# First layer of a graph network: messages added to their rows in HBM by accumulating scatters, in place of a sort by source and a second sum

## The diff under test

The sort by source goes, and with it the masks, running counts and products of the first stage and the whole third stage. Instead, four copies ("lanes") of a table of 6400 rows of 256 numbers are cleared in HBM from a tile of zeros. The scatter of each block of the second stage adds its rows to the table at the source's row, block j of a group to lane j, and waits until the addition before it in the same lane has landed. Two edges of one block with the same source would be two additions to one row in one transfer, so equal sources are merged ahead of it: the block's sources are loaded a second time as a row that is broadcast to all partitions, a weighted comparison of sources (a 128 x 128 matrix, VectorE) replaces the identity in the product that turned the one-hots, and each edge thereby gets the sum over all edges of its source; a second comparison finds those that have an earlier equal, and they go to spare rows behind the table. In the node stage GpSimd loads the four lanes of each tile and adds them. ScalarE no longer weighs the messages, and the order of the second stage's waits changes (a record load may run two groups ahead of its landing, and VectorE and ScalarE wait for groups sent, not landed). The diff, cut to its core:

```diff
--- before.py
+++ after.py
...
+LANES = G
...
-    NG = -(-((E + (GE - 1) * NT) // GE) // 4) * 4
-    NX = NG + 4
-    GP = NX // 4
+    RT = NT * P + P
...
-        msg_dram = nc.dram_tensor("msg_dram", [E + GE, MSG], F32).ap()
+        src_dram = nc.dram_tensor("src_dram", [E + GE, 1], F32).ap()
+        lane_dram = nc.dram_tensor("lane_dram", [LANES * RT, D], F32).ap()
...
-        mask = [arena_n[0:EP, MASKW - (2 - q) * ET:MASKW - (1 - q) * ET] for q in range(2)]
-        before = arena_n[:, SPARE:SPARE + P]
+        zeros = arena_n[:, MASKW - ZW:MASKW]
...
-            with sp.Fori(0, NGM) as it:
-                start = first_rows(block_row, it * G, G)
-
-                sp.wait_ge(s_recs, 64 * it + HEAD)
-                for j in range(G):
-                    sp.dma_start(at(rec_all, it * G + j, 4, 4),
-                                 rec_dram[bass.ds(start[j], P), :]).then_inc(s_recs, 16)
...
+            def load_records(it):
+
+                for u in range(4):
+                    start = first_rows(block_row, it * (4 * G) + u * G, G)
+                    past(sp, m_loc, it * 4 + (u - 3))
+                    sp.sem_inc(e_gate, 1)
+                    past(sp, s_recs[u % 2], it * (256 * G // 4) + (u // 2) * (32 * G))
+                    sp.sem_inc(e_gate, 1)
+                    for j in range(G):
+                        sp.dma_start(at(rec_all, it * (4 * G) + (u * G + j), 4, 4),
+                                     rec_dram[bass.ds(start[j], P), :]).then_inc(s_recs[u % 2], 16)
+                        sp.dma_start(src_row[:, u, j * P:(j + 1) * P],
+                                     src_dram[bass.ds(start[j], P), 0].partition_broadcast(P)).then_inc(s_recs[u % 2], 16)
...
-            def load_messages(g, start, u):
-
-                sp.wait_ge(a_sum, nth(g - 4, HEAD))
-                sp.dma_start(msgs[:, u].rearrange("p j c -> p (j c)"),
-                             msg_dram[bass.ds(start, GE), :].rearrange("(p j) c -> p (j c)", p=P)).then_inc(a_in[u], 16)
-
-            with sp.Fori(0, NG // 4) as it:
-                start = first_rows(row_of, it * 4, 4)
-                for u in range(4):
-                    load_messages(it * 4 + u, start[u], u)
-            load_messages(NG, first_rows(row_of, NG, 1)[0], 0)
...
-            with pool.Fori(0, NGM // 4) as it:
+            pool.wait_ge(s_cleared, 16 * LANES)
+
+            def add_messages(it):
+
                 for u in range(4):
                     pool.wait_ge(m_loc, nth(it * 4 + u))
-                    pool.wait_ge(m_msg, nth((it * 4 + u) * 4 + 3, HEAD))
-                    pool.sem_inc(m_gate, 1)
+                    pool.wait_ge(m_msg, nth(it * 16 + (u * 4 + 3), HEAD))
+                    pool.sem_inc(e_gate, 1)
                     for j in range(G):
+                        lane = j
+                        past(pool, m_out[lane], it * 64 + u * 16)
+                        pool.sem_inc(e_gate, 1)
                         nc.gpsimd.indirect_dma_start(
-                            out=msg_dram, in_=msgs[:, u, j, :], in_offset=None,
+                            out=lane_dram, in_=msgs[:, u, j, :], in_offset=None,
                             out_offset=bass.IndirectOffsetOnAxis(ap=idxq[:, u, j:j + 1].bitcast(U32), axis=0),
-                            bounds_check=E - 1, oob_is_err=False,
-                        ).then_inc(m_out[u], 16)
+                            compute_op=ALU.add,
+                        ).then_inc(m_out[lane], 16)
+                    pool.sem_inc(m_sent, 1)
+
+            add_messages(0)
+            with pool.Fori(1, NGM // 4) as it:
+                add_messages(it)
+            for q in range(LANES):
+                pool.wait_ge(m_out[q], 16 * NGM)
+
+            half = Chain(pool, n_half)
+            padd = nc.gpsimd.tensor_tensor
+
+            def load_lanes(t, q):
+                nc.gpsimd.dma_start(lanes[:, q, :].rearrange("p (l d) -> p l d", l=LANES),
+                                    rows(lane_dram.rearrange("(l r) d -> r l d", l=LANES), t)).then_inc(n_ld[q], 16)
+
+            def sum_lanes(t, q, rounds, more):
+                x = lanes[:, q, :]
+                pool.wait_ge(n_ld[q], rounds * 16 + 16)
+                half(padd(x[:, 0:2 * D], x[:, 0:2 * D], x[:, 2 * D:4 * D], ALU.add))
+                past(pool, n_at, t)
+                padd(sums_sb, x[:, 0:D], x[:, D:2 * D], ALU.add).then_inc(n_sums, 1)
+                if more:
+                    pool.wait_ge(n_sums, t + 1)
+                    pool.sem_inc(e_gate, 1)
+                    load_lanes(t + 2, q)
+
+            load_lanes(0, 0)
+            load_lanes(1, 1)
+            with pool.Fori(0, (NT - 3) // 2) as it:
+                half.loop(0, it, 2)
+                for q in range(2):
+                    sum_lanes(it * 2 + q, q, it, True)
+            half.loop_ended(0, (NT - 3) // 2, 2)
+            for t in range(NT - 3 - (NT - 3) % 2, NT):
+                sum_lanes(t, t % 2, t // 2, t + 2 < NT)
...
-            def mask_bucket(b, q):
-                past(act, s_prod, b - 1)
-                act.wait_ge(s_side, b + 2 * NB)
-                step(nc.scalar.activation(apart, src_bk, ACT.Abs, bias=at(bk_no[0:EP, :], b)))
-                nc.scalar.activation(mask[q], apart, ACT.Relu, bias=ones[0:EP, 0:1], scale=-1.0).then_inc(s_side, 1)
...
+            wide = zeros.unsqueeze(1).broadcast_to([P, RT * D // (P * ZW), ZW])
+            for q in range(LANES):
+                act.dma_start(lane_dram[q * RT:(q + 1) * RT, :].rearrange("(p r) d -> p (r d)", p=P).rearrange(
+                    "p (a z) -> p a z", z=ZW), wide).then_inc(s_cleared, 16)
...
-                        nc.scalar.activation(msgs[:, u, j, 0:D], ps[:, 2 + j, 0:D], ACT.Copy,
-                                             scale=recq[:, u, 4 * j + 2:4 * j + 3]).then_inc(m_msg, 1)
+                        nc.scalar.activation(msgs[:, u, j, :], ps[:, 2 + j, 0:D], ACT.Copy).then_inc(m_msg, 1)
...
-            def sums_rows(t):
-                past(act, n_at, t)
-                nc.scalar.activation(sums_sb, at(agg_all, t, D, MSG), ACT.Copy).then_inc(n_sums, 1)
...
-            held = step.done
-            with dve.Fori(0, NB // 2) as it:
-                step.loop(held, it, 2)
-                for q in range(2):
-                    m = mask[q]
-                    dve.wait_ge(s_side, nth(it * 2 + q, 2 * NB))
-                    step(nc.vector.tensor_tensor_scan(scan[q], one_row, m, at(base[0:EP, :], it * 2 + q),
-                                                      ALU.mult, ALU.add))
-
-                    dve.wait_ge(s_psum, nth(it * 2 + (q - 2), HEAD))
-                    tt(prod[q], scan[q], m, ALU.mult).then_inc(s_prod, 1)
-            step.loop_ended(held, NB // 2, 2)
...
                     step(move(recq[:, u, :], at(rec_all, g, 16, 16)))
 
-                    local, there = rec(u)[:, :, 1], rec(u)[:, :, 3]
+                    r = rec(u)
+                    local = r[:, :, 1]
                     step(stt(out=local, in0=at(block_left, g, G, G), scalar=slot_end[:, :], in1=local,
                              op0=ALU.add, op1=ALU.max))
-                    step(ts(far[:, :], local, float(P), float(FAR), ALU.is_ge, ALU.mult))
-                    step(tt(there, there, far[:, :], ALU.max))
-                    onehot(oh[:, q, 0:GE], rec(u)[:, :, 1]).then_inc(m_oh, 1)
-                    step(nc.vector.tensor_copy(idxq[:, u, :], rec(u)[:, :, 3]))
-                    step(nc.vector.tensor_copy(sloc_i[:, :], rec(u)[:, :, 0]))
-                    step(ts(sloc_i[:, :], sloc_i[:, :], P - 1, None, ALU.bitwise_and))
-                    nc.vector.tensor_copy(msgs[:, u, :, D], sloc_i[:, :]).then_inc(m_loc, 1)
+                    onehot(oh[:, q, 0:GE], local)
+                    for j in range(G):
+                        ins = ts(oh[:, 2 + q, j * P:(j + 1) * P], src_row[:, u, j * P:(j + 1) * P], r[:, j, 0:1], r[:, j, 2:3],
+                                 ALU.is_equal, ALU.mult)
+                    ins.then_inc(m_oh, 1)
+                    for j in range(G):
+                        ins = stt(out=junk[:, j // 2, (j % 2) * P:(j % 2 + 1) * P], in0=src_row[:, u, j * P:(j + 1) * P], scalar=r[:, j, 0:1], in1=earlier_of,
+                                  op0=ALU.is_equal, op1=ALU.mult, accum_out=again[:, j:j + 1])
+                    step(ins)
+                    step(ts(row_at[:, :], again[:, :], 0.0, aside[:, :], ALU.is_gt, ALU.mult))
+                    step(tt(row_at[:, :], row_at[:, :], r[:, :, 0], ALU.max))
+                    tt(idxq[:, u, :], row_at[:, :], lane_at[:, :], ALU.add).then_inc(m_loc, 1)
...
-            step(nc.vector.memset(agg_all, 0.0))
-            dve.wait_ge(a_in[0], 16)
-
-            def mask_pads(g, u):
-
-                local = msgs[:, u, :, D]
-                step(stt(out=local, in0=slot128[:, :], scalar=at(left, g), in1=local,
-                         op0=ALU.subtract, op1=ALU.max))
-
-            mask_pads(0, 0)
```

(149 more changed lines are left out.)

175 lines of the change are left out of this document (69 added, 106 removed).

## The computation

```python
# first layer: edge_row = src, edge_col = dst
msgs = edge_val[:, None] * x[edge_col]
agg = segment_sum(msgs, edge_row, num_segments=N_NODES)
out = relu(einsum('ni,oi->no', agg, W))
x = layernorm(x + out)
# second layer, per edge: kron = relu(layer_norm(outer(npj[src], npj[dst]) @ Wk + bk))
# summed by dst; softmax of logits over dst; context = segment sum of hv[src] * a; GRU; layer norms
x = layernorm(x + second_layer(x, src, dst, ...))
```

## The kernel as it stood

| | us |
|---|---|
| time, median of 3 runs | 8756.29 (8753.81 to 8762.87) |
| profiled execution, its span | 8758.3 |

### Profiler output for the unedited kernel

How to read it: one execution, slowest core, us unless ns; L and a number is a source line. 1 busy time by engine, 2 the same in 40 slices (tenths; PEclk the granted TensorE clock), 3 DMA queues, 4 the chain that set the end, 5 groups by cost and what they waited for, 6 DMA issues and landing times.

```text
span 8758.3 us, 170641 instructions
## 1 busy us (share of the span) xinstructions
PE 6376.2 (73%) x32727; PEld 4090.8 (47%) x32728; DVE 5654.7 (65%) x16286; ACT 4055.1 (46%) x11127; POOL 4200.1 (48%) x4339
## 2 busy tenths in 40 slices
PE   5254666666666999977767777777777777777998
PEld 4123444444444777733344444444444444444444
DVE  8783444444444666655567777777777777776777
ACT  7243444444443000033356566666666666665333
POOL 0005777777776000000067677676767676764100
PEclk9686788887788999966689999999999999999888
DMA  0113333333322888755578777777777777776100
GB/s 14 1 32 104 103 104 103 103 103 104 103 101 96 263 263 262 250 209 222 227 217 221 204 212 209 209 212 204 213 205 212 207 211 207 212 205 176 52 19 18
DMA packets 973554, 1399.03 MB, mean 160 GB/s; under 512 B 378859, under 2 KB 744925, under 8 KB 960329
## 3 DMA queue, kind: packets, MB, share of 16 engines
q1 hardware_dynamic: 761663, 797.51, 30.6%
q0 software_dynamic: 208448, 596.38, 23.7%
q10 hardware_dynamic: 3012, 1.51, 0.1%
HBM read 986.32 MB, written 415.51 MB: 160 GB/s over the span
## 4 chain that ended last, share of the span: by engine, by line
PE 34%; DVE 16%; issue 16%; DMA 13%; ACT 8%; SPq 8%; POOL 3%; DVEq 2%; ACTq 1%; POOLq 0%
DMA arena_n<-rec_dram 9%; PE ps L2041 7%; SPq L559 7%; PE ps L1939 5%; PE ps L1836 4%; ACT junk L1026 4%; PE ps L2059 3%; PE ps L2050 3%; DMA arena_e<-msg_dram 3%; DVE arena_e L1607 3%; PE ps L1954 2%; DVE arena_r L1328 2%; DVE arena_e L1671 2%; ACT L1047 2%; POOL msg_dram L823 2%
## 5 line engine op out<-in xcount | busy, mean ns | idle before, releaser
L844 POOL DMA_INDIRECT arena_n<-tab_dram,idxs x2624 | 2544.6, 970 | 2636.3 <-DVE idxs L1582 1579.6
L2041 PE MATMUL ps<-arena_n 126*128 126x257 f32 x5234 | 1706.7, 420 | 769.3 <-DVE arena_e L1607 759.5
L823 POOL DMA_INDIRECT msg_dram<-arena_e,idxq x1616 | 1583.0, 980 | 510.6 <-issue 451.6
L2041 PEld LDWEIGHTS ps<-arena_n 126*128 126x128 f32 x5234 | 864.0, 196 | 1285.5 <-DVE arena_e L1607 1168.2
L1928 PE MATMUL ps<-arena_n,arena_r 128*128 x3232 | 1031.3, 474 | 354.8 <-ACT arena_r L935 353.8
L1607 DVE COPY arena_e<-ps 128x257 f32<-128x257 f32 x1962 | 805.3, 421 | 629.2 <-ACT junk L1026 625.4
L1026 ACT ACTIVATE junk<-ps 128x256 f32<-128x256 f32 x2617 | 986.3, 382 | 398.3 <-PE ps L2041 306.4
L1671 DVE SCALAR_TENSOR_TENSOR arena_e<-arena_e,rstd,ps 128x256 f32<-128x256 f32 x2608 | 1075.2, 475 | 31.5 <-DVE rstd L1677 16.1
L940 ACT ACTIVATE arena_e<-ps,recq 128x256 f32<-128x256 f32 x1616 | 733.6, 475 | 603.4 <-PE ps L1928 598.0
L1928 PEld LDWEIGHTS ps<-arena_n,arena_r 128*128 128x128 f32 x3232 | 717.1, 233 | 582.5 <-issue 468.5
L1939 PE MATMUL ps<-arena_e,oh 128*128 128x256 f32 x3520 | 815.9, 387 | 87.1 <-DVE oh L1357 85.8
(11 more groups left out here) (343 smaller groups left out, 8954.8 us busy)
## 6 DMA issues: line engine op xcount, KB each, us to landing
arena_n<-m_dram SPq DMA_DIRECT2D x2624, 126.5 KB
arena_e<-msg_dram SPq DMA_DIRECT2D x441, 514.0 KB, 4.5
m_dram<-arena_e SPq DMA_DIRECT2D x49, 1413.5 KB, 4.9
m_dram<-arena_e SPq DMA_DIRECT2D x49, 1285.0 KB, 4.5
arena_n<-tab_dram,idxs POOLq DMA_INDIRECT x2624
hist_dram<-arena_r SPq DMA_DIRECT2D x163, 253.0 KB
arena_n<-rec_dram SPq DMA_DIRECT2D x1616, 2.0 KB
msg_dram<-arena_e,idxq POOLq DMA_INDIRECT x1616
```

The source lines that it names most:

```text
L823: nc.gpsimd.indirect_dma_start(out=msg_dram, in_=msgs[:, u, j, :], in_offset=None, out_offset=bass.IndirectOffsetOnAxis(ap=idxq[:, u, j:j ...
L844: nc.gpsimd.indirect_dma_start(out=feat[:, u, i, :], out_offset=None, in_=tab_dram, in_offset=bass.IndirectOffsetOnAxis(ap=idxs[:, u, i:i ...
L2041: mm(ps[:, bank_of(i), 0:HC], prods_t[0:KM, s % 2, j * P:(j + 1) * P], m_ring[0:KM, i, :], start=True, stop=True).then_inc(e_h, 1)
```

## Forecast, written ahead of the run

The prediction took GpSimd to bound the second stage, with a new wait for landings lengthening it: 8756 - 880 (third stage) - 260 (sort) + 680 (lane wait) + 20 (reading lanes back), about 8320 us, range 7720 to 8900.

## Measured

The edit saved 3.1% of the run time.

The kernel after took 8487.43 us (median of 4 runs, 8470.69 to 8497.29) where the kernel before took 8755.48 us in the same measurement: a ratio of 0.969, 95% interval 0.9677 to 0.9704. It is 268 us faster. The profiled execution's span is 8481.9 us.

The account below looks back on a forecast made before the run.

Parts of the forecast that it names:

- a wrong mechanism: Second stage: each scatter waits for the addition before it in its lane to land, making the stage 680 us longer.
- the third stage: Stage taken out: TensorE's 3520 matmuls at 2074 per 520 us, hence about 880 us off the path.
- the sort: First-stage loop taken out: 50 buckets at two VectorE instructions, 38 per 100 us, about 260 us off.
- GpSimd bounds the second stage: Second stage: 1616 scatters at 0.97 us plus 0.30 us of issue, 2070 us; no gain from VectorE or TensorE.
- a longer time of GpSimd: Second stage, strongest slower case: GpSimd needing longer per scatter, 8.5 us per lane, 1370 us more, kernel about 9010 us.
- a longer landing: Second stage, same slower case: additions landing later, 8.5 us per lane, 1370 us more, kernel about 9010 us.
- The lane wait: Second stage: scatter waits for the one four earlier to land, 6.8 us per lane and group, 680 us longer.
- a misread landing: Second stage before the change: a plain scatter read as landing about 5.6 us after its start.
- Reading the lanes back: Node stage: loading the lanes may add 20 us.

## Review

### Why the prediction came near, and where its steps failed

The change made the kernel 268 us faster (8487.4 us after 8755.5), where 8320 us had been predicted with a range of 7720 to 8900. That it came near is in part luck: a wrong mechanism made it 358 us too short in one stage, and gains that nobody foresaw gave half of that back.

- **What was taken out.** The prediction gave the third stage, which summed the messages by source, 880 us, from the rate of TensorE's matmuls; from the last scatter to the node stage there are now 26.3 us in place of 905.8, 879.5 less. It gave the sort 260 us, from VectorE's 38 instructions per 100 us; the scatters start 277.5 us earlier. Both ran with nothing else beside them, so the counts and rates of the trace gave their times.

- **What bounds the second stage.** That GpSimd bounds the second stage, which scatters the messages, was right, and it still does: it is busy for 2606 of 3116 us, and nearly all the rest is issue between its scatters.

- **The step that failed.** The prediction held the time of a scatter on GpSimd to be the same, 0.97 us, and made the stage 680 us longer through a new wait: an addition must land before the next goes into its lane (its copy of the table), which was put at 6.8 us for a group of four scatters, one in each lane. The stage became 1038 us longer, and the main cause is the scatter itself: one that adds takes GpSimd 1.54 us at the least (1.614 on the mean) where one that writes took 0.97 (0.980). Over 1616 scatters that is 1024.5 of the 1038 us. With the addition alone taken out, and all waits and comparisons kept, the scatter was back at 0.96 us, the stage at 2274.9 us in place of 3115.6, and the kernel at 7642.0 us. So 841 of the 1038 us go with the addition; the other 197 are what the stage with plain scatters still takes longer than before, with GpSimd waiting for landings and VectorE for record loads that the longer scatters had covered. Half the bytes per row left the 1.54 us as they were, so it is not the bytes. The prediction had named a longer time of GpSimd only as a way to end slower, beside a longer landing.

- **The lane wait.** Under it lay a misread landing. In the trace of the kernel before, the prediction counted back from the scatter at 1506.90 us, which it took for the first of its group, to the one whose landing let VectorE go on at 1501.00 us, and read 5.6 us from start to landing. Counted from the stage's first, that scatter is the 591st, the third of its group; so the one that VectorE waited for started at 1497.94 us, 3.1 us ahead, and not near 1495.4. The end of the stage says the same: the first load that waits for the last landing is issued 3.5 us after the last scatter's start in the kernel before, 3.1 us with the addition taken out, and 4.6 us in the kernel after. By the semaphore updates in the traces the median landing is 2.7, 4.1 and 4.8 us after the start. Four adding scatters and their issue take 7.4 us, so the next one into a lane hardly ever waits: GpSimd's idle time that ended with a landing is 53 us, of it 124 times the 0.30 us of issue. With eight lanes in place of four it is 51 us, and the 80 us that the stage lost are, but for 16, a shorter mean scatter, whose cause is open. So the wait that the prediction built on costs next to nothing here.

- **Reading the lanes back.** The prediction added 20 us for it; the node stage, in which they are read, became 39 us shorter, 633.5 us after 672.6. TensorE's 1599 matmuls in it took 482 us in place of 506, at a mean granted clock of 0.66 after 0.62; whether that is the cause was not tried.

- **The edge stage.** Nobody changed it, the prediction gave it nothing, and it became 116 us shorter, 3633 us after 3749. In the kernel before, ScalarE stood at two places of the stage's loop with no releaser in the profile, 213 us in all; after, one of the two is gone (92 us over 38 loops), and 134 us are left. Each of these stalls over 1 us ends about 2 us after a packet of the instruction queue has started. Putting the data back to about where it lay left the stage at 3646.6 us. Moving ScalarE's code by 28 idle instructions made it 3586.4 us, took the stalls away and halved the packets of the instruction queue, 224 after 419. So the place of the code moves this stage by tens of microseconds, through waits for instructions, as far as one run shows it. That this accounts for the 116 us is only argued: the stalls are 79 us shorter, the move that was to bring the lost one back did not, and TensorE's granted clock, 0.97 on the mean after 0.95, is not separated from it.

The sum of the misses is the miss: 358 us more in the scatters, less 17 for the sort, 59 in the node stage and 116 in the edge stage, about 166 us above 8320.

### What to carry to other kernels

The price on GpSimd of a transfer that it issues depended here on what the transfer does, and not on the bytes of its rows: before an adding scatter replaces a plain one in a stage that GpSimd bounds, time one adding scatter, and multiply. The Trainium skill ("DMA: Bandwidth & Descriptors", section "SWDGE vs HWDGE vs iDMA") states that adding during a transfer can be issued from GpSimd alone; every adding scatter here is on GpSimd, and no run tried another engine. When a landing is read from a wait, count the instructions from the stage's start to know which group the wait belongs to, and check it where a stage ends, with the first load that waits for the last landing. Where a stage that the change does not touch moves by some per cent, look for waits without a releaser, and for packets of the instruction queue just ahead of their ends, before explaining it by the data.

### What the runs showed of the hardware

- An adding scatter of 128 rows of 1 KB took GpSimd 1.54 us, with rows of 512 B too, and a plain one to the same table 0.96 us.
- Adding made three times the packets: 144 a scatter, with half rows too, and 48 for a plain one.
- By the semaphore updates in the traces a plain scatter landed 2.7 us after its start on the median in the kernel before, 4.1 us in the kernel with the addition taken out, and an adding one 4.8 us.
- Some adding scatters took longer beside VectorE's work: in the kernel after, from 1200 to 2000 us, the 201 that ran beside no comparison took 1.54 us on the mean, the 82 beside a group's comparisons of all three kinds 1.91, and the 22 beside the one-hot and the weighted comparison alone 1.54. The Trainium skill ("SBUF — State Buffer", section "SBUF: two separate sides") says that some VectorE instructions lock GpSimd out of a port that it needs to write descriptors. The 1.91 us agree with it, the 22 do not show it, and with the addition taken out the effect is small: 0.99 us for 106 beside the one-hot and the weighted comparison, 0.96 for 177 beside none. No run isolated it, and it is at most 1616 x (1.614 - 1.542) = 116 us.
- ScalarE can stand once per loop for its instructions, with no releaser in the profile: all 114 such stalls over 1 us in the edge stages before and after end about 2 us after a packet of the instruction queue started. 28 idle instructions ahead in its program took them away, halved that queue's packets (224 after 419) and made the stage 47 us shorter.
